# Graph attention and a mixture of experts on one core: x in two layouts, a centred projection, maxima by chunks, scores summed in PSUM

**Profiler page.** One profiled execution on the slowest core, in us unless ns is written; L12 is line 12 of the kernel. 1 busy time (PEld: TensorE's weight loads), 2 busy tenths in 40 slices (PEclk: granted clock), 3 DMA queues, 4 the chain that ended last, 5 costly groups with the idle time before them and its releaser, 6 DMA issues.

```text
span 364.4 us, 9318 instructions
## 1 busy us (share of the span) xinstructions
PE 296.8 (81%) x2146; PEld 240.0 (66%) x2147; DVE 294.5 (81%) x974; ACT 247.2 (68%) x746; POOL 217.3 (60%) x290
## 2 busy tenths in 40 slices
PE   0375879999999998899989743999999999999800
PEld 0364762312688776777767622999999999999800
DVE  6787749999679887888878974049999999999995
ACT  5388670000688788777887545799999999999400
POOL 7677541080726766567656850077777778777781
PEclk9999899999999999999999755799999999999965
DMA  7994420201010000000610000091111112011112
GB/s 221 290 426 102 53 49 3 43 2 43 0 41 6 1 3 0 0 0 0 208 39 0 1 0 3 27 405 63 32 33 29 29 29 57 29 29 29 32 54 58
DMA packets 22495, 22.48 MB, mean 62 GB/s; under 512 B 5983, under 2 KB 19895, under 8 KB 22071
## 3 DMA queue, kind: packets, MB, share of 16 engines
q1 hardware_dynamic: 22041, 21.83, 20.3%
q10 hardware_dynamic: 432, 0.39, 0.4%
HBM read 12.28 MB, written 4.82 MB: 47 GB/s over the span
## 4 chain that ended last, share of the span: by engine, by line
PE 56%; DVE 15%; issue 9%; ACT 8%; POOL 3%; DMA 2%; ACTq 1%; DVEq 1%; POOLq 1%; SPq 0%
PE PS L1082 17%; PE PS L1105 16%; PE PS L985 8%; PE PS L965 5%; ACT WH L875 3%; PE PS L966 3%; ACT prb L860 2%; DVE dif L619 2%; POOL rstd L340 2%; PE PS L1020 2%; DVE stats L514 2%; DVE slot_b L643 2%; PE PS L1026 2%; PE PS L1025 2%; DMA ROWS<-em_dram 2%
## 5 line engine op out<-in xcount | busy, mean ns | idle before, releaser
L985 PEld LDWEIGHTS PS<-WH,prb 128*128 128x128 f32 x512 | 65.9, 194 | 21.4 <-issue 12.9
L985 PE MATMUL PS<-WH,prb 128*128 (+1 forms) x512 | 66.4, 273 | 9.7 <-ACT prb L860 9.6
L1082 PE MATMUL PS<-WH,ROWS 128*128 (+1 forms) x512 | 70.4, 282 | 2.1 <-ACT ROWS L893 2.1
L1082 PEld LDWEIGHTS PS<-WH,ROWS 128*128 128x128 f32 x512 | 64.6, 198 | 2.6 <-issue 2.3
L619 DVE TENSOR_TENSOR dif<-lre,PS 128x512 f32<-128x512 f32 x64 | 43.7, 683 | 16.9 <-ACT lre L855 16.4
L855 ACT ACTIVATE lre<-PS 128x512 f32<-128x512 f32 x64 | 38.7, 605 | 24.9 <-PE PS L1020 22.2
L340 POOL TENSOR_TENSOR rstd<-rstd,neg_half 128x4 f32<-128x4 f32 x48 | 50.6, 1054 | 4.0
L893 ACT ACTIVATE ROWS<-LM 128x258 f32 x128 | 47.5, 434 | 0.9 <-issue 0.8
L754 DVE SCALAR_TENSOR_TENSOR dif<-slot_b,mv,gammab 128x128 f32<-128x128 f32 x64 | 40.3, 688 | 5.0 <-POOL rstd L340 5.0
L860 ACT ACTIVATE prb<-dif 128x512 f32<-128x512 f32 x64 | 40.8, 637 | 2.0 <-DVE dif L619 1.9
L571 DVE TENSOR_REDUCE mx<-PS 128x512 f32 (+1 forms) x64 | 38.4, 678 | 3.5 <-PE PS L966 3.5
(11 more groups left out here) (140 smaller groups left out, 591.5 us busy)
## 6 DMA issues: line engine op xcount, KB each, us to landing
out<-elu SPq DMA_DIRECT2D x16, 256.0 KB, 2.3
ROWS<-mix_dram SPq DMA_DIRECT2D x1, 3072.0 KB, 13.2
LX<-ROWS SPq DMA_DIRECT2D x1, 2048.0 KB, 15.9
LM<-ROWS SPq DMA_DIRECT2D x1, 2048.0 KB, 13.5
LM<-in_L_ffn_W SPq DMA_DIRECT2D x1, 1024.0 KB
ROWS<-in_L_ffn_W SPq DMA_DIRECT2D x2, 512.0 KB
ROWS<-mix_dram SPq DMA_DIRECT2D x2, 512.0 KB, 4.5
ROWS<-prb SPq DMA_DIRECT2D x1, 768.0 KB
```

Of the source, the lines that this page charges most:

```text
L985: last = nc.tensor.matmul(PS[:, bank, o:o + AVW], prb[:, k % 2, h * P:h * P + P], v, start=True, stop=True)
L1082: last = nc.tensor.matmul(PS[:, k, m * P:m * P + P], w1s[:, q, k, j, c * P:c * P + P], zt, start=True, stop=True)
```

**Timings so far.**

- median of 3 runs: 367.08 us (366.76 to 368.21)
- span of the profiled execution: 364.4 us
- busy: TensorE, VectorE, ScalarE, GpSimd: 296.8, 294.5, 247.2, 217.3 us
- first attention matmul on the chain (L1020): at 91.77 us
- first expert matmuls on the chain (L1082): at 225.59 us
- last expert matmuls on the chain (L1105): at 342.22 us, 1.79 us long
- ScalarE, positive part of a batch's scores (L855): 605 ns
- ScalarE, exponential of a batch's scores (L860): 637 ns

**Task.**

```python
x = x + gnn(layernorm(x), adj)                     # 4 heads of 32
x = x + ffn(layernorm(x))                          # 8 experts, 2 per batch

def gnn(x, adj):
    Wh = einsum('bnf,hfd->bhnd', x, W)
    e  = ei[:, :, :, None] + ej[:, :, None, :]     # ei, ej: Wh against the halves of a
    e  = where(e > 0, e, 0.2 * e)
    e  = where(adj > 0, e, -9e15)
    return elu(einsum('bhij,bhjd->bhid', softmax(e), Wh))

def ffn(x):                                        # the routing is by batch
    logits = mean(x, axis=1) @ Wr + br             # two softmaxes, top 2 of 8
    h = gelu(x @ W1[e] + b1[e])                    # 128 -> 256
    y = h @ W2[e] + b2[e]                          # 256 -> 128
    return layer_norm(sum of the two w * y + x) * gamma + beta
```

**Change tried.** x is loaded twice, as rows of nodes and as rows of features, so that the first normalisation and the transposes of TensorE are left out. The projection uses weights with the mean taken out, and ScalarE scales by the inverse deviation as it copies out of PSUM. The first two stages become one loop over eight chunks of eight batches. In the attention the positive part is written back to its PSUM bank by ScalarE, and the mask and the score are added to it by two more matmuls, without VectorE. The expert bias b1 is folded into W1, and one Gelu of 512 columns stands for four of 128. GpSimd applies the second normalisation with two scalars per batch. The host lays out x, the weights and the output.

```diff
+        @block.gpsimd
+            def inverse_std(c):
+                pool.wait_ge(a_st, CH * (c + 1))
+                wait(pool, a_kept, CH * c)
...
+                link(tt(dif, s[:, :, 1], s[:, :, 4], ALU.subtract))
+                tt(tot, s[:, :, 2], s[:, :, 5], ALU.add).then_inc(p_link, 1)
...
+                link(tt(sq, dif, dif, ALU.mult))
+                ts(tot, tot, 1.0 / P, EPS, ALU.mult, ALU.add).then_inc(p_link, 1)
...
+                link(ts(sq, sq, 0.25, None, ALU.mult))
+                link(tt(var, sq, tot, ALU.add))
+                tt(rstd1[:, c * CH:(c + 1) * CH], var, neg_half[:, :], ALU.pow).then_inc(a_rstd, 1)
+            def score_parts(c):
+                pool.wait_ge(a_kept, CH * (c + 1))
...
+                link(copy(part(0), e))
+                link(tt(r, e, part(0), ALU.subtract))
+                link(copy(part(1), r))
+                tt(part(2), r, part(1), ALU.subtract).then_inc(s_parts, 1)
+            def max_parts(c):
+                pool.wait_ge(t_mx, CH // 2 * (c + 1))
...
+                link(tt(one(top), one(mx[:, c * ROWN:(c + 1) * ROWN]), heads(c, HS + 1, HS + 2), ALU.add))
+                link(ts(low, top, 1.0 / ALPHA - 1, 0.0, ALU.mult, ALU.max))
+                link(tt(low, low, top, ALU.add))
+                link(copy(part(0), low))
+                link(tt(r, low, part(0), ALU.subtract))
+                link(copy(part(1), r))
+                tt(part(2), r, part(1), ALU.subtract).then_inc(m_parts, 1)
+            for m in range(NCH + 2):
+                if m < NCH:
+                    inverse_std(m)
+                if 0 <= m - 1 < NCH:
+                    score_parts(m - 1)
+                if m >= 2:
+                    max_parts(m - 2)
...
+        @block.vector
+            def maxima(c):
+                for u in range(c * CH // 2, (c + 1) * CH // 2):
+                    dve.wait_ge(t_ps, u + 1)
+                    bank = 3 + 2 * (u % 2)
+                    nc.vector.tensor_reduce(mx[:, u * 2 * HEADS:(u + 1) * 2 * HEADS],
+                                            PS[:, bank:bank + 2, :].rearrange("p a (h j) -> p (a h) j", j=P),
+                                            AX.X, ALU.max).then_inc(t_mx, 1)
+            for m in range(1, NCH + 2):
+                if m < NCH:
+                    stats(m)
+                if m >= 2:
+                    maxima(m - 2)
...
+        @block.scalar
+            def keep_projection(c):
+                act.wait_ge(a_rstd, c + 1)
...
+                for k in range(CH):
+                    b = c * CH + k
+                    act.wait_ge(a_wh, b // 2 + 1)
+                    nc.scalar.activation(
...
+                        ACT.Identity, scale=rstd1[:, b:b + 1]).then_inc(a_kept, 1)
+            def leaky(b):
+                act.wait_ge(x_s, b + 1)
+                nc.scalar.activation(PS[:, b % 4, :], PS[:, b % 4, :], ACT.Relu,
+                                     scale=1.0 / ALPHA - 1).then_inc(x_l, 1)
+            def probabilities(b):
+                act.wait_ge(x_mp, b + 1)
+                wait(act, x_av, b - 3)
+                nc.scalar.activation(prb[:, b % 4, :], PS[:, b % 4, :], ACT.Exp, scale=ALPHA).then_inc(x_p, 1)
...
+        @block.tensor
+            def bounds(c):
+                pe.wait_ge(rows_ej[c], 16)
+                pe.wait_ge(rows_ei[c], 16)
...
+                for u in range(c * CH // 2, (c + 1) * CH // 2):
+                    wait(pe, t_mx, u - 1)
+                    for k in range(2):
+                        bank = 3 + 2 * (u % 2) + k
+                        nc.tensor.matmul(PS[:, bank, :], identb[:, :], mask4[:, :], start=True, stop=False)
+                        last = nc.tensor.matmul(PS[:, bank, :], sel_ej[:, :],
+                                                ROWS[:, (2 * u + k) * 512:(2 * u + k + 1) * 512], start=False, stop=True)
+                    last.then_inc(t_ps, 1)
+            for m in range(NCH + 3):
+                if m < NCH:
+                    project(m)
+                if m in FOLD_AT:
+                    fold(FOLD_AT.index(m))
+                if 0 <= m - 1 < NCH:
+                    turn_scores(m - 1)
+                if 0 <= m - 2 < NCH:
+                    bounds(m - 2)
+                if m >= 3:
+                    turn_maxima(m - 3)
+            pe.wait_ge(t_mx, NB // 2)
+            pe.wait_ge(c_kept, 5)
+            pe.wait_ge(m_kept, NCH)
...
+            def shifted(b):
+                pe.wait_ge(x_l, b + 1)
+                nc.tensor.matmul(PS[:, b % 4, :], mask4[:, 0:P], ident4[:, :], start=False, stop=False,
+                                 skip_group_check=True)
+                nc.tensor.matmul(PS[:, b % 4, :], LX[:, b * P:(b + 1) * P], ROWS[:, b * 512:(b + 1) * 512],
+                                 start=False, stop=True, skip_group_check=True).then_inc(x_mp, 1)
```

More of the change, by code:

```diff
@@ L33 @@
 HEADS, HS = 4, 32
-COLS = HS + 2
-WHC = HEADS * COLS
+PC = HS + 2
+WC = HS + 3
+WHC = HEADS * WC
 AVW = 64
@@ L145, in gat_moe_kernel @@
         ones = sb("ones", [P, P])
+        b1mean = sb("b1mean", [1, P])
         ids = sb("ids", [1, 2 * NB], U32)
         wtok = sb("wtok", [P, 2 * NB])
-        PS = ctx.enter_context(nc.psum_tensor("PS", [P, 8, 512], F32))
[L151 to L155, removed]
@@ L156, in gat_moe_kernel @@
-        consts, chain, wx_ready, ones_set = sem("consts"), sem("chain"), sem("wx_ready"), sem("ones_set")
-        lx_zeroed, zero_set = sem("lx_zeroed"), sem("zero_set")
-        b1_turned, b1_laid = sem("b1_turned"), sem("b1_laid")
+        fst = sb("fst", [P, 2, GRP * 6])
+        fmv = sb("fmv", [P, 2, GRP * 2])
+        frs = sb("frs", [P, 2, GRP])
+        r0, r1, rr, yy = (bufs[:, 2 * n:2 * n + 2, :] for n in range(4))
+        xb = xtr[:, 2, :].rearrange("p (q c) -> p q c", q=2)
+        LXF = LX[:, 0:4 * 512].bitcast(F32)
@@ L189, in wait, with batches, group, zt_group @@
             eng.wait_ge(s, n)
[L191 to L227, removed]
+        def batches(tile, b, count=1):
+            return tile[:, b * P:(b + count) * P]
+        def group(tile, g):
+            return tile[:, g * 512:(g + 1) * 512]
+        def zt_group(g):
+            return WH[:, g * GRP * WHC:(g + 1) * GRP * WHC].rearrange("p (b c) -> p b c", c=WHC)[:, :, 0:P]
+        def heads(c, lo, hi):
+            return WH[:, c * CH * WHC:(c + 1) * CH * WHC].rearrange("p (n c) -> p n c", c=WC)[:, :, lo:hi]
         def experts(engine, at_token, count):
@@ L305, in _ @@
+            for c in range(2, NCH):
+                load(c)
             sp.dma_start(brb[:, :], br.partition_broadcast(NB)).then_inc(ld_f, 16)
@@ L321, in _ @@
                              ).then_inc(mix_in[c], 16)
-            def store(n, q):
-                wait(sp, f_o, GRP * (n + 1))
-                sp.dma_start(out[bass.ds(n * GRP, GRP)].rearrange("b p f -> p b f"),
-                             elu[:, q, :].rearrange("p (b f) -> p b f", f=P)).then_inc(stored[q], 16)
-            groups(sp, store, 0, GROUPS, 2, 0)
+            for g in range(GROUPS):
+                sp.wait_ge(f_o, GRP * (g + 1))
+                sp.dma_start(out[:, g * 512:(g + 1) * 512], oo[:, g % 2, :]).then_inc(stored[g % 2], 16)
             for q in range(2):
@@ new lines, in max_parts @@
+            def max_parts(c):
+                pool.wait_ge(t_mx, CH // 2 * (c + 1))
+                wait(pool, m_turned, c - 1)
+                top, low, r = (emt[:, n, :] for n in range(3))
+                one = lambda v: v.rearrange("p (n o) -> p n o", o=1)
+                part = lambda p: parts2[:, c % 2, p, :]
+                link(tt(one(top), one(mx[:, c * ROWN:(c + 1) * ROWN]), heads(c, HS + 1, HS + 2), ALU.add))
[5 more added lines that the diff above has]
+                tt(part(2), r, part(1), ALU.subtract).then_inc(m_parts, 1)
@@ new lines, in _, with residual @@
+            for g in range(GROUPS):
+                second_norm(g)
+            pool.wait_ge(ld_f, 16 * 4)
+            ts(betab[:, :], betab[:, :], -1.0, None, ALU.add).then_inc(beta_less, 1)
+            pool.wait_ge(beta_less, 1)
+            pool.wait_ge(x_u, GROUPS)
+            pool.wait_ge(x_x1, GROUPS)
+            def residual(g):
+                q = g % 2
+                wait(pool, f_r1, GRP * (g - 1))
+                for k in range(GRP):
+                    b = g * GRP + k
+                    ts(r0[:, q, k * P:(k + 1) * P], batches(X, b), rstd2[:, b:b + 1], nb2[:, b:b + 1],
+                       ALU.mult, ALU.add).then_inc(f_z, 1)
+                for c, (lo, _) in enumerate(MIX_LOTS):
+                    if g == lo:
+                        pool.wait_ge(mix_in[c], 16)
+                pool.wait_ge(f_z, GRP * (g + 1))
+                tt(r0[:, q, :], r0[:, q, :], group(B2M, g), ALU.add).then_inc(f_zb, 1)
+                wait(pool, f_o, GRP * (g - 1))
+                tt(as3(xb[:, q, :]), as3(group(X, g)), betab[:, :].unsqueeze(1).to_broadcast([P, GRP, P]),
+                   ALU.add).then_inc(f_xb, 1)
```

(213 more changed lines are left out.)

913 lines of the change are left out of this document (313 added, 600 removed).

**Estimate beforehand.** It took a ring of VectorE's maxima and GpSimd's steps to bound the first part, and TensorE the attention and experts. 367 + 41 (later attention) - 10 (saved in attention) gave about 398 us, range 378 to 414.

**After the run.** New time over old: 1.1282, so slower.

The changed kernel takes 414.58 us (median of four executions, 414.04 to 416.51) against 367.5 us of the kernel before, four executions as well: a ratio of 1.1282, 95% interval 1.1242 to 1.1321. That is 47 us slower. It lies 0.6 us above the range that was given and 17 us above the time that was forecast.

What follows compares the result with a forecast made beforehand.

Steps and rivals of the forecast that it cites:

- The ring: First part, chunk loop: GpSimd's parts of a chunk's maxima precede the next inverse deviation and score parts, which precede the next bounds.
- the sum for the start of attention: First bounds 30 us, five full turns 72, a short one 11, last two chunks' bounds 12, folds 4, way back 4.
- Maxima and GpSimd take turns.: Chunk loop: GpSimd's parts wait for all maxima of a chunk, and the next bounds wait for GpSimd's later steps.
- A turn of 14.5 us: Chunk loop: reductions with first matmuls 6.1 us, linked GpSimd steps 2.6, inverse deviation 3.3, score parts beside projection 2.1, transposes 0.4.
- First bounds at about 30 us: Start of the chunk loop: the first chunk's bounds on TensorE were put at about 30 us.
- Folds of W1, about 4 us in all: First part: the folds of W1 were to add about 4 us before attention starts.
- Attention starts near 133 us: End of the first part: attention starts some 41 us later than the 91.77 us of the kernel before.
- 10 us saved in the attention, nothing after it: Attention: 6.8 us a group instead of 7.44, about 10 us less in sixteen; experts' matmuls unchanged within 2 us.
- The strongest way to the other side: GpSimd's small steps overlap, turn 8 us: attention near 92 us, time 357 us; faster by over 0.5% had chance 0.08.
- the rest as it was put: Beside the full turns: first bounds 30 us, short turn 11, last two chunks' bounds 12, folds 4, maxima's way back 4.

**Why the direction and the mechanism were right and the size was short.**

The main cause of the 47 us is the order of two programs in the new chunk loop. In each turn TensorE makes the bounds of a chunk (matmuls that put its masked scores into PSUM), VectorE takes their maxima, and GpSimd cuts these maxima into parts. The inverse deviation of a later chunk stands behind the maxima of an earlier one on two engines: on GpSimd behind the parts of the maxima, and on VectorE by way of the statistics, which come after the maxima. TensorE needs that inverse deviation, by way of a scaled copy of ScalarE that frees its PSUM banks, to finish the projection that stands in its program ahead of the next chunk's bounds. So the loop is a ring, about 15 us a turn, in which VectorE and GpSimd stand idle for each other. With both orders changed (and the later steps of the maxima moved along) and every other part of the change kept, the kernel took 368.6 us instead of 414.58: opening the ring is worth 46 us. Attention then started at 107.30 us instead of 152.41, still 15.5 us later than before the change; the savings behind it make up for most of that. Either order changed alone leaves it closed: 405.97 us with the parts of the maxima one turn later, 415.42 us with the statistics one turn earlier. A third way to open it, TensorE's bounds ahead of the projection, was not tried.

The ring was forecast. The step that failed is the sum for the start of attention, 133 us where 152.41 was measured: it put the first bounds at about 30 us without a term for the loads and the score rows' trip through DRAM (they began at 42.04), and the folds of W1 at 4 us (8.3 stood on the chain).

- **"Maxima and GpSimd take turns."** Right, and seen in the trace: VectorE waited 71.6 us for bounds, and GpSimd 68.5 us for maxima. It was incomplete: the prediction knew the order on GpSimd only, and not the statistics on VectorE. With the parts of the maxima one turn later, the five full turns took 80.4 us instead of 82.0, and GpSimd waited 48.0 us for the statistics instead. The forecast for the changed kernel did not hang on this.
- **A turn of 14.5 us.** Near: 15.1, 15.1 and 15.5 us in the first three. Four reductions and the first matmuls took 6.5 us (6.1 was said), the parts of the maxima 2.2 (2.6), the inverse deviation 3.3 (3.3), copies and projection 2.9 (2.1), transposes 0.2 (0.4). The projection came out longer because its second half ran at a granted clock of 0.50, 2.18 us for eight matmuls after 6.5 us of idle time; the half that followed other matmuls at once, at 1.00, took 1.15 us. The bounds show the same two levels, with 512 columns every 0.43 us after an idle stretch and every 0.22 us later.
- **First bounds at about 30 us.** This is the term that failed most: they began at 42.04 us, 12 us late. The first store of score rows was issued at 29.98 us, behind six loads of x whose issue took 8.2 us, and landed 8.39 us later; the rows were back in SBUF at 41.6 us. Loading most of x behind the score rows brought the first maxima 3.0 us forward and the time to 410.22 us. In that run the rest was held by the x of the third chunk, which came at 31.2 us: its statistics, inverse deviation and projection stand ahead of the first bounds, and the projection ended at 39.14 us.
- **Folds of W1, about 4 us in all.** Too small. The folds (of b1 and the mean) stand between a projection and the transposes, and three of them took 3.7, 2.6 and 2.0 us on the chain, the longest at a granted clock of 0.50 (100.67 to 106.56 us). The turns with the first two took 19.0 and 17.3 us, against 15.1 to 15.5 us of the three before them. Moving the fold to the end of the turn gave 408.17 us, 6.4 us less. The five full turns took 82.0 us, where turns and folds were put at 76.
- **Attention starts near 133 us.** It started at 152.41 us: 12.0 us from the late first bounds, 6.0 from the turns with the folds, and 1.4 from the rest.
- **10 us saved in the attention, nothing after it.** From its start to the first expert matmuls 8.2 us were saved: the loop gave more than was said (6.40 us a group, not 6.8) with TensorE busy 102.0 of 102.6 us, and took 10.6 us less in all; the drain and routing gave 2.4 us of that back. The experts and the end were 4.3 us shorter where none was expected.
- **The strongest way to the other side, a turn of 8 us and a time of 357 us.** The small steps of GpSimd did not overlap of themselves (seven of 0.21 to 0.33 us took 2.2 us); with both orders changed, turns of 6.6 to 9.1 us came about, and the time was still 368.6 us, because attention then started at 107.30 us and not near 92. The 92 does not come out of the prediction's own terms either: five turns of 8 us with the rest as it was put (30 + 40 + 11 + 12 + 4 + 4) give 101 us, and so some 366 us.

TensorE's lower clock was not a main cause: extra matmuls in the idle time raised the granted clock in the loop from 0.78 to 0.95, the five full turns took 75.9 us instead of 82.0, and the time was 411.46 us. With the ring open the clock was at 0.94 without them, and TensorE was without a matmul for 11.6 of 66.0 us of the loop, not 43.6 of 110.4. No step of the work was removed to win back 46 us, only the order within the engines' programs changed, with the waits that go with it.

**What to carry to other kernels.**

When a loop over chunks runs on engines that work in order, follow, for one turn, the chain from an engine's result back to the same engine a turn later, over all programs: here the longest such ring, and not the busiest engine, was the turn. Look for every edge that closes it before moving one: here work for an old chunk stood ahead of work for a new one on two engines, and either of them kept the ring closed (80.4 us for the five full turns with the parts of the maxima moved, 82.0 with nothing moved; 14.7 us for a turn with the statistics moved). The sign here was a stretch in which no engine was near full (TensorE, the busiest, at 67 of 110 us) and two of them waited some 70 us of 110, while the busy time of VectorE and ScalarE over the whole kernel had fallen by 60 and 45 us.

**What the runs showed that was not expected.**

- The power on GpSimd took 1668 ns on 8 columns, against 1054 ns on 4 before the change; a multiplication or sum of 8 columns took about 200 ns. By these two it costs some 150 ns a column, an estimate from (1668 - 1054) / 4.
- A 48 KB store behind 3 MB of loads on the same queue took 8.39 us to land; the median of the eight such stores was 1.5 us. With five of the six 512 KB loads ahead of it moved behind it, the first store was issued at 28.62 us and the load that waits for it at 33.07, about 4.4 us later.
- Cutting one edge of the ring was worth 8.6 us, the other alone nothing, and both together 46 us: the effects of the single changes did not add up.
